# Second attention of a language-model layer: a head's three products stacked on 48 rows, exponentials with the maxima as biases

### What does this kernel compute?

```python
def _L0_ffn_ref(x, Wq, Wk, Wv, Wo, Wff):      # B, S, D = 128, 128, 256; HEADS = 16; dh = 16
    q, k, v = split_heads(x @ Wq), split_heads(x @ Wk), split_heads(x @ Wv)
    scores = jnp.einsum('bqd,bkd->bkq', q, k) / jnp.sqrt(jnp.asarray(D, x.dtype))
    attn = jax.nn.softmax(scores, axis=-1)
    out = jnp.einsum('bkq,bkv->bqv', attn, v)
    z = out.reshape(B, H, S, dh).transpose(0, 2, 1, 3).reshape(B, S, L)
    z = _l2_normalize(z @ Wo)
    z = _l2_normalize(z @ Wff)
    return jax.nn.gelu(z, approximate=False)
h = h + _L0_attn_ref(_layernorm(h), ...)      # first attention: 16 heads of 64
h = h + _L0_ffn_ref(_layernorm(h), ...)       # second attention: 16 heads of 16
```

### What does the change do?

The queries and keys of a tile are now made with tokens on the partitions (the weights are the moving side, 512 columns at a time). ScalarE writes the high parts twice, with two casts, and VectorE the low parts once, into rows of one token that hold for each head 64 columns: high, high and low of the query, and low, high and high of the key, 48 columns in use. One DMA transpose of 128 x 2,048 elements per tile turns this into 16 blocks of 128 x 128, each with two heads of 64 rows. A head's scores are then one matmul of 64 rows, 16 of them zero. The maxima are written as float32, scaled by VectorE into `bias2`, and given to eight exponentials of 128 columns each as biases; four of them run in the same step, before the `v` job's copy, and four at the start of the next. `less_max2` is gone. The order of a round's heads in `f` and in the values changes with the pairs of rows.

```diff
...
         o_f = sb("o_f", [P, 2, 4, HD], F32)
         oT_hi = sb("oT_hi", [P, T, HC, P], F16)
         oT_lo = sb("oT_lo", [P, T, HC, P], F16)
-        qk2 = sb("qk2", [P, 2, 2, 2 * D], F16)
-        k2p = sb("k2p", [P, 2, 4, 2, D], F16)
+
+
+        qk2 = sb("qk2", [P, 2 * (H * HALF + DH2)], F16)
+        qk2T = sb("qk2T", [P, 2, 2, H // 2, P], F16)
         v2 = sb("v2", [P, 2, D], F32)
-        neg_max2 = sb("neg_max2", [P, 2, 2, 4], BF16)
+        neg_max2 = sb("neg_max2", [P, 8], F32)
+        bias2 = sb("bias2", [P, 8], F32)
         f = sb("f", [P, 2, 2, 8, P], F32)
         sum2 = sb("sum2", [P, 2, H], F32)
         rsum2 = sb("rsum2", [P, 2, H], F32)
...
         st_w2 = [in_hi[:, i * 512:(i + 1) * 512].rearrange("p (c n) -> p c n", c=DC) for i in range(3)]
         st_wo2 = in_hi[:, 1536:2048].rearrange("p (c n) -> p c n", c=DC)
         st_wff, wo2T, st_wf = [in_lo[:, i * 512:(i + 1) * 512].rearrange("p (c n) -> p c n", c=DC) for i in range(3)]
+
+        qk2_highs = qk2[:].rearrange("p (w r) -> p w r", w=2)[:, :, 0:H * HALF].rearrange(
+            "p w (h c) -> p w h c", c=HALF)[:, :, :, 0:2 * DH2].rearrange("p w h (i c) -> p w h i c", i=2)
+        qk2_lows = qk2[:, 2 * DH2:2 * DH2 + 2 * (H * HALF - 2 * DH2)].rearrange("p (w r) -> p w r", w=2).rearrange(
+            "p w (h c) -> p w h c", c=2 * DH2)[:, :, 0:2 * H - 1:2, 0:DH2]
         AB = ctx.enter_context(nc.psum_tensor("scores1", [P, 2, 512], F32))
...
                         sp.sem_inc(sp_past, 1)
                         ge(sp, s2_ps, count(it, W, d, 2 * t - 2))
                         sp.sem_inc(sp_past, 1)
-                        for j in range(8):
-                            r = slice(j * DH2, (j + 1) * DH2)
-                            sp.dma_start(k2p[r, t % 2, j % 4], qk2[r, t % 2, :, D:2 * D]).then_inc(k2_in[t % 2], 16)
+                        sp.dma_start_transpose(qk2T[:, t % 2].rearrange("p w h n -> p (w h) n"),
+                                               qk2[:, 0:2 * H * HALF]).then_inc(qk2_in[t % 2], 16)
                     if s == 5 and 2 in live:
                         ge(sp, out_sum, count(it, 1, 2, 1))
                         sp.sem_inc(sp_past, 1)
...
                     nc.scalar.activation(oT_hi[:, t, e * C4:(e + 1) * C4].rearrange("p c n -> p (c n)"), b,
                                          ACT.Copy).then_inc(high[kind], 1)
                 elif kind == "qk2":
-                    ge(act, s2_ps, count(it, W, d, 2 * n - 2))
-                    ge(act, k2_in[n % 2], count(it, 2 * 128, d, n // 2 * 128))
-                    nc.scalar.activation(qk2[:, n % 2, 0], b, ACT.Copy).then_inc(high[kind], 1)
+
+                    if n == 0:
+                        act.wait_ge(qk2_zero, 1)
+                    ge(act, qk2_in[(n - 1) % 2], 16 * (2 * (it - d) + (n + 1) // 2))
+                    nc.scalar.activation(qk2_highs[:, 0], b[:, 0:D].rearrange("p (h c) -> p h c", c=DH2).unsqueeze(
+                        2).broadcast_to([P, H, 2, DH2]), ACT.Copy)
+                    nc.scalar.activation(qk2_highs[:, 1], b[:, D:2 * D].rearrange("p (h c) -> p h c", c=DH2).unsqueeze(
+                        2).broadcast_to([P, H, 2, DH2]), ACT.Copy).then_inc(high[kind], 1)
                 elif kind == "v2":
                     ge(act, v2n_ok, count(it, T, d, n - 1))
                     nc.scalar.activation(v2[:, n % 2], b[:, 0:D], ACT.Copy).then_inc(done[kind], 1)
...
                                              accum_out=ss[:, e, n:n + 1]).then_inc(ss_ok, 1)
                     nc.scalar.activation(z2[:, n], b[:, D:2 * D], ACT.Copy).then_inc(done[kind], 1)
-            def exp2(it, d, v):
+            def exp2(it, d, v, some):
                 t, c = v // 2, v % 2
-                act.wait_ge(s2_less, count(it, W, d, v + 1))
+                act.wait_ge(m2_ok, count(it, W, d, v + 1))
                 ge(act, made["z"], count(it, T, d, t - 1))
-                nc.scalar.activation(f[:, t % 2, c].rearrange("p (b m) n -> p b (m n)", b=2), EF[:], ACT.Exp,
-                                     scale=SCALE2).then_inc(f_exp, 2)
+                for h in some:
+                    ins = nc.scalar.activation(f[:, t % 2, c, h], EF[:, h // 4, h % 4 * P:(h % 4 + 1) * P], ACT.Exp,
+                                               scale=SCALE2, bias=bias2[:, h:h + 1])
+                ins.then_inc(f_exp, 1)
             def normed(it, d, t):
...
             def iteration(it, live):
                 for s in range(STEPS):
                     for d, v in before(s, live, "s2"):
-                        exp2(it, d, v)
+                        exp2(it, d, v, range(4, 8))
                     for kind, d, n in jobs(s, live, 0):
                         if kind != "wo":
                             taken(it, kind, d, n)
...
                         nc.scalar.activation(e_f[:, w % 2].rearrange("p b c n -> p b (c n)"), AB[:], ACT.Exp,
                                              scale=SCALE1).then_inc(e_exp, 1)
                     for kind, d, n in jobs(s, live, 1):
+                        if kind == "v":
+                            for dd, v in at("s2", s, live):
+                                exp2(it, dd, v, range(0, 4))
                         if kind != "pv":
                             taken(it, kind, d, n)
+                    if "v" not in [kind for kind, _, _ in jobs(s, live, 1)]:
+                        for d, v in at("s2", s, live):
+                            exp2(it, d, v, range(0, 4))
                     if s == 2 and -1 in live:
                         normed(it, -1, 2)
                         normed(it, -1, 3)
...
                                             oT_hi[:, t, cs].rearrange("p c n -> p (c n)"),
                                             ALU.subtract).then_inc(done[kind], 1)
                 elif kind == "qk2":
-                    nc.vector.tensor_tensor(qk2[:, n % 2, 1], b, qk2[:, n % 2, 0], ALU.subtract).then_inc(done[kind], 1)
+                    nc.vector.tensor_tensor(qk2_lows, b.rearrange("p (w h c) -> p w h c", w=2, c=DH2),
+                                            qk2_highs[:, :, :, 0], ALU.subtract).then_inc(done[kind], 1)
                 elif kind == "pv":
                     pv = b[:, 0:4 * VW].rearrange("p (g d) -> p g d", d=VW)
                     nc.vector.reciprocal(rsum[:, n % 2], pv[:, :, HD]).then_inc(o_r, 1)
...
                 ge(dve, made["z"], count(it, T, d, t - 1))
                 for e in range(2):
                     half = nc.vector.tensor_tensor(
-                        v2n[:, t % 2].rearrange("p (h b) e d -> p h b e d", b=2)[:, :, e, e],
-                        v2[:, t % 2].rearrange("p (h b d) -> p h b d", b=2, d=DH2)[:, :, e],
-                        rsum2[:, t % 2].rearrange("p (h b) -> p h b", b=2)[:, :, e].unsqueeze(2).broadcast_to(
-                            [P, H // 2, DH2]), ALU.mult)
+                        v2n[:, t % 2].rearrange("p (c a b) e d -> p c a b e d", c=2, b=2)[:, :, :, e, e],
+                        v2[:, t % 2].rearrange("p (c a b d) -> p c a b d", c=2, b=2, d=DH2)[:, :, :, e],
+                        rsum2[:, t % 2].rearrange("p (c b a) -> p c b a", c=2, b=2)[:, :, e].unsqueeze(3).broadcast_to(
+                            [P, 2, H // 4, DH2]), ALU.mult)
                 half.then_inc(v2n_ok, 1)
             def iteration(it, live):
...
                         first_norm(it)
                     for d, v in at("s2", s, live):
                         dve.wait_ge(s2_ps, count(it, W, d, v + 1))
-                        ge(dve, s2_less, count(it, W, d, v - 1))
-                        nc.vector.tensor_reduce(out=neg_max2[:, v % 2], in_=EF[:].rearrange("p b (c n) -> p b c n", c=4),
-                                                op=ALU.max, axis=AX.X, negate=True).then_inc(m2_ok, 1)
+                        nc.vector.tensor_reduce(out=neg_max2[:].rearrange("p (b c) -> p b c", b=2),
+                                                in_=EF[:].rearrange("p b (c n) -> p b c n", c=4),
+                                                op=ALU.max, axis=AX.X, negate=True).then_inc(m2_raw, 1)
+                        dve.wait_ge(m2_raw, count(it, W, d, v + 1))
+                        ge(dve, f_exp, count(it, 2 * W, d, 2 * v))
+                        nc.vector.tensor_scalar(bias2[:], neg_max2[:], SCALE2, None, ALU.mult).then_inc(m2_ok, 1)
                     for kind, d, n in jobs(s, live, 1):
                         if kind != "v2":
                             rest(it, kind, d, n)
...
                         ins = TR(b[:, c * P:(c + 1) * P], x2[:, n % 2, c * P:(c + 1) * P], ident[:])
                 elif kind == "qk2":
                     pe.wait_ge(done["x2T"], count(it, T, d, n + 1))
-                    x = [(x2T_hi[:, i], x2T_lo[:, i]) for i in range(DC)]
-                    for a in range(2 * DC):
-                        ins = product(b[:, a * P:(a + 1) * P],
```

(37 more changed lines are left out.)

### What did one profiled run look like?

How to read it: one execution, slowest core, us unless ns; L and a number is a source line. 1 busy time by engine, 2 the same in 40 slices (tenths; PEclk the granted TensorE clock), 3 DMA queues, 4 the chain that set the end, 5 groups by cost and what they waited for, 6 DMA issues and landing times. The chain is left out here.

```text
span 3138.5 us, 103877 instructions
## 1 busy us (share of the span) xinstructions
PE 3028.7 (97%) x43982; PEld 2085.8 (66%) x43982; DVE 2404.0 (77%) x4621; ACT 1766.9 (56%) x3212; POOL 1897.2 (60%) x1913
## 2 busy tenths in 40 slices
PE   3999999999999999999999999999999999999985
PEld 1567666666666666666666666666666666666663
DVE  3678777778777778777778777778777777777774
ACT  2455655655655555655655655555555555655643
POOL 2656566666566666566666566666566666566561
PEclk8999999999999999999999999999999999999998
DMA  2001001111001111001111001111001110001000
GB/s 84 15 22 34 21 28 34 35 29 33 22 28 34 35 30 32 22 28 34 35 29 32 21 28 34 36 31 31 22 27 34 35 33 29 22 28 34 29 28 28
DMA packets 98960, 96.27 MB, mean 31 GB/s; under 512 B 33985, under 2 KB 85442, under 8 KB 98498
## 3 DMA queue, kind: packets, MB, share of 16 engines
q1 hardware_dynamic: 86210, 56.06, 5.9%
q0 software_dynamic: 12288, 33.57, 3.7%
HBM read 39.20 MB, written 16.78 MB: 18 GB/s over the span
## 5 line engine op out<-in xcount | busy, mean ns | idle before, releaser
L375 POOL TENSOR_TENSOR e_lo<-e_f,e_hi 128x1024 f16<-128x1024 f32 x256 | 545.2, 2130 | 21.9
L536 ACT ACTIVATE e_f<-scores 128x1024 f32<-128x1024 f32 x256 | 262.0, 1023 | 333.3 <-PE scores L818 308.7
L361 POOL TENSOR_SCALAR_AFFINE_SELECT e_f<-e_f 128x1024 f32<-128x1024 f32 x256 | 281.6, 1100 | 220.0 <-ACT e_f L536 219.4
L472 ACT ACTIVATE q_hi<-ring,bias_qk 128x512 f16<-128x512 f32 x256 | 175.9, 687 | 399.7 <-PE ring L700 399.7
L700 PE MATMUL ring<-xT_hi,w_hi 128*128 128x512 f16 x1024 | 390.4, 381 | 6.9 <-DVE oT_lo L598 5.0
L700 PE MATMUL ring<-xT_lo,w_hi 128*128 128x512 f16 x1024 | 390.1, 381 | 0.0
L700 PE MATMUL ring<-xT_hi,w_lo 128*128 128x512 f16 x1024 | 389.9, 381 | 0.0
L588 DVE SCALAR_TENSOR_TENSOR q_lo<-ring,bias_qk,q_hi 128x512 f16<-128x512 f32 x256 | 191.9, 750 | 204.8 <-ACT q_hi L472 204.7
L681 DVE TENSOR_REDUCE neg_max<-scores 128x8 bf16<-128x1024 f32 x256 | 312.0, 1219 | 22.6 <-PE scores L848 22.1
L588 DVE SCALAR_TENSOR_TENSOR k_lo<-ring,bias_qk,k_hi 128x512 f16<-128x512 f32 x256 | 192.3, 751 | 160.8 <-ACT k_hi L472 160.5
L644 DVE TENSOR_REDUCE sum<-f 128x8 f32<-128x1024 f32 x256 | 309.6, 1209 | 4.6 <-ACT f L501 4.6
(11 more groups left out here) (156 smaller groups left out, 9243.8 us busy)
## 6 DMA issues: line engine op xcount, KB each, us to landing
k2p<-qk SPq DMA_DIRECT2D x1024, 16.0 KB, 1.8
h<-h SPq DMA_DIRECT2D x32, 512.0 KB, 3.6
out_dram<-y SPq DMA_DIRECT2D x32, 512.0 KB, 3.0
rows<-in_L_tok_weight_dram,idx POOLq DMA_INDIRECT x128
res<-in_L_tok_weight_dram,idx POOLq DMA_INDIRECT x128
q_hi<-in_L_attn_Wq_dram SPq DMA_DIRECT2D x1, 1024.0 KB
q_lo<-in_L_attn_Wk_dram SPq DMA_DIRECT2D x1, 1024.0 KB
k_hi<-in_L_attn_Wv_dram SPq DMA_DIRECT2D x1, 1024.0 KB
```

The lines of the kernel that those rows point to most:

```text
L361: nc.gpsimd.affine_select(out=ef, in_=ef, compare_op=ALU.is_ge, fill=0.0, base=0, pattern=[[0, 2 * C4], [1, P]], channel_multiplier=-1).th ...
L375: nc.gpsimd.tensor_tensor(e_lo[:, w % 2].rearrange("p b c n -> p (b c n)"), e_f[:, w % 2].rearrange("p b c n -> p (b c n)"), e_hi[:, w % 2 ...
L472: nc.scalar.activation(hi[:, n], b, ACT.Identity, bias=bias_qk[:, w, n:n + 1]).then_inc(high[kind], 1)
L536: nc.scalar.activation(e_f[:, w % 2].rearrange("p b c n -> p b (c n)"), AB[:], ACT.Exp, scale=SCALE1).then_inc(e_exp, 1)
```

### How long did it take before?

| | before |
|---|---|
| time, median of 3 runs | 3139.97 us (3139.48 to 3140.38) |
| the profiled execution | 3140.25 us, its span 3138.5 us |
| TensorE busy (matmuls) | 3028.7 us, 97% |
| TensorE weight loads | 2085.8 us, 66% |
| VectorE busy | 2404.0 us, 77% |
| ScalarE busy | 1766.9 us, 56% |
| GpSimd busy | 1897.2 us, 60% |
| granted TensorE clock, mean | 0.99 |

### What happened to the run time?

Change in run time: -1.6%.

| | before | after |
|---|---|---|
| time, median | 3140.06 us (4 runs) | 3090.85 us (3090.13 to 3091.19, 4 runs) |
| ratio, with its 95% interval | | 0.9843 (0.9826 to 0.986) |
| TensorE busy | 3028.7 us, 97% | 2839.6 us, 92% |
| VectorE busy | 2404.0 us, 77% | 2501.9 us, 81% |
| ScalarE busy | 1766.9 us, 56% | 2080.0 us, 67% |

The account below looks back on a forecast made before the run. It took TensorE, busy 23.86 of 23.90 us over two steps, as the bound: 0.93 us less a round, 238 us over 256 rounds, gives 2,902 us; 15 us of waits makes 2,917, between 2,872 and 3,010.

Parts of the forecast that it names:

- TensorE's share: TensorE, each of 256 rounds: wide products 0.50 us and scores 0.43 us less, 0.93 in sum, 238 us in all.
- The transposes: One DMA transpose per tile replaces eight key copies: under 10 us expected, about 12 available before the scores, no stall.
- ScalarE's added work: Eight narrow exponentials and a second cast on ScalarE: at most 1.5 us more a round, staying at some 9.9 of 11 us.
- Waits: TensorE waiting for other engines' late results, such as the sums VectorE makes before attention-value products: 15 us in all.
- The one wait that it named: Products of attention and values wait for VectorE's sums, starting 0.4 us earlier in the step; within the 15 us for waits.
- The scaling called small: VectorE gains a small scaling of the maxima, behind its reduction and before the exponentials; no separate time given.

### Why was the prediction wrong?

It forecast 2,917 us, between 2,872 and 3,010; the kernel took 3090.85. The direction was right and the size was not.

- *TensorE's share.* A round is eight heads of the second attention for one sequence; there are 256. It forecast 0.93 us less a round (0.50 for the two wide products that subtract the maxima, 0.43 for the scores), 238 us. The scores' time fell from 0.67 to 0.25 us and the wide products took 0.44; steps without a stall became 0.85 to 0.88 us shorter, about 222 us over 256 rounds. That is 16 us of the miss.
- *The transposes.* It expected each to land in under 10 us without a stall. They landed in 4.3 us, and in the steady state nothing waited for them.
- *ScalarE's added work.* It forecast up to 1.5 us a round. Its busy time rose by 313 us, 1.22 us a round. It put the level at 9.9 of 11 us a step, from a stretch busier than the mean: over 400 us it was 280.06, 8.1 us in a step of 11.5.
- *Waits: the step that failed.* It put "15 us" on all waits for other engines, without a row that gives them. TensorE's stalls rose from 0.83 to 5.77 us per period of eight steps, in which four sequences pass, about 155 us over the kernel, and the drain at the end became 6 us longer. The one wait that it named, ahead of the second attention's products of attention and values, is 0.39 us a period, about 12 us in all; the others, 1.72 us for GpSimd's masked and split exponentials above all, weren't in it. A busy share says whether an engine can keep up over a long stretch. It doesn't say whether the one result that TensorE needs next stands behind something new in that engine's order.
- *The scaling called small.* It was counted as a small instruction. It is one for half of its 256 instances (median 172 ns), but the mean is 510 ns, since the others end only with a GpSimd instruction. Without it the kernel took 3053.46 us; with the same work in a kind of instruction that always took 161 to 165 ns, 3061.91 us.

The main cause of the measured outcome: the change takes about 222 us off TensorE, and about 160 us of that return as stalls behind other engines' chains, most of them made by the exponentials' half of the change, which puts a scaling of the maxima on VectorE and eight narrow exponentials with biases on ScalarE where TensorE subtracted the maxima ahead of one wide exponential: the stalls are 5.77 us a period with both halves and 2.09 without this one. What these sums leave over, the 49 us measured against 62, lies mostly in the last iterations, whose time grew and didn't shrink. With the stacking alone, the maxima subtracted by TensorE and one wide exponential as before, the kernel took 3072.44 us, 18 us less than with both halves, although TensorE had about 112 us more to do. Within that half, the eight narrow exponentials, four of which stand ahead of the copy of the values, cost 43.5 us against two of 512 columns without biases at the same places (3047.33 us), and the scaling 37.4 us. The rest are chains that had just enough slack before, and that TensorE now reaches sooner: GpSimd's gathers, masks and splitting, whose result TensorE reads in the first attention's product with the values, cost it a stall of 0.21 us a period before the change and cost 1.72 us now. Moving the gathers behind the masks removed that stall and brought only 12.3 us, since another took its place. With the wide exponentials, no scaling and the gathers moved, all at once, the kernel took 2984.23 us, against about 2,918 if TensorE's saving had counted in full (3140 less 222).

What stays open: of the 43.5 us, how much is the width of the exponentials and how much their biases wasn't told apart, and no run moved the narrow ones behind the copy of the values, so what their place costs isn't shown. The 2.2 to 3.05 us of stalls per period that were left with all three edits were located but not removed.

### What carries over to other kernels?

When one engine is 97% busy and a change takes 7% off it, bound the gain by the slack of every result it consumes and not by the others' busy shares: list, for a steady period, when each result is ready and when it is read, and subtract the saving from each slack. The traces suggest, though no run here moved only that, that work which leaves the full engine should go behind the instructions on the other engines that free a buffer or feed the next product, not ahead of them. A tiny VectorE instruction of a kind that waits for a busy GpSimd should be costed by its mean (510 ns here) and not by its median (172).

### What did the runs show of the hardware?

- A scaling of eight numbers per partition on VectorE took between 170 and 1941 ns as an instruction with its only tensor in SBUF, and 161 to 165 ns, 256 times out of 256, as an instruction with one operand in SBUF and one in PSUM. In a stretch of 2,500 us, 109 of 217 of the first kind were long and ended together with a GpSimd instruction; of the second kind 110 of 219 ran beside one, and none was long. The Trainium skill, "SBUF — State Buffer", section "Who interferes with whom", says that a VectorE instruction with at most one SBUF input, outside the two-port modes, does not contend with GpSimd; the second form agrees with that.
- Narrow exponentials overlap: one of 128 columns with a bias lasts 388 ns on average, but four start within 1.00 us, 0.25 us each. By the budget in "ScalarE: Activation LUTs" of the Trainium skill, section "Rules for kernel authors", about 0.3 us plus 0.83 ns an element, an estimate is 0.41 us each: that is near the duration here, and above the spacing. A copy of 512 columns holds ScalarE for 0.48 to 0.49 us (from 1516.55 to 1517.04 and on to 1517.52), so that four narrow exponentials take twice as long as one instruction with the same columns.
- One DMA transpose of 128 x 2,048 two-byte elements landed in 4.3 us (median of 128; the longest 6.3), beside the rest of the kernel's traffic. With 128 of them the DMA packets rose from 98,960 to 316,006, and GpSimd's and VectorE's long instructions kept their durations (2129 as against 2130 ns for GpSimd's subtraction, 691 as against 692 for the low part of the values).
